# Paired statistics, shared-expert banks and identity products in a fused attention and expert layer

### What is the reference?

```python
x1 = x + layernorm(attn(layernorm(x)))
out = x1 + layernorm(experts(layernorm(x1)))

def attn(x):
    a = tanh(einsum('ble,hde->blhd', x, Wa) + Wa_b)
    b = einsum('ble,hde->blhd', x, Wb) + Wb_b
    # scan over l: h = a * h + b, giving hs
    Dx = x @ D_w.T + D_b
    out = (einsum('blhd,hkd->blhk', hs, C_w) + C_b) * Dx[:, :, None, :]
    out = ln(out, hn_g, hn_b)                        # per token and head
    z = (Dx + einsum('h,blhd->bld', head_w, out)) / 8 @ Wout.T + Wout_b
    u = z + ln(z, norm_g, norm_b)
    return (u + gelu(u @ F1.T + f1_b) @ F2.T + f2_b) @ proj.T + proj_b

def experts(x):
    shared = new_gelu(x @ Wfc_s + bfc_s) @ Wproj_s + bproj_s
    # softmax of x @ Wr, top 2 of 8 experts, gates normalised to 1
    routed = sum(gate[:, e:e+1] * (new_gelu(x @ Wfc[e] + bfc[e]) @ Wproj[e] + bproj[e])
                 for e in range(8))
    return shared + routed
```

### Which lines change?

- The statistics of two token tiles are taken by one instruction: it reads the two tiles' elements alternately, and its results for the even and the odd elements are then the results of the two tiles. The aggregation behind it and VectorE's arithmetic on the heads' variances are gone; GpSimd scales the sum of squares and adds epsilon.
- The heads that VectorE adds and those that GpSimd adds are no longer added to each other, but multiplied by `wout` one after the other into the same bank.
- For chunks 0 and 1 the routing and the shared expert use the blocks' banks `p_s` and `p_q`, and the next chunk's scaling no longer waits for the shared expert.
- At the end TensorE adds the shared part and the two routed parts by products with the identity, with twelve products of the bias row between that nothing reads; the banks feed statistics and normalisation directly, and result buffers are no longer reused.
- ScalarE applies one Gelu to a single column ahead of the feed-forward, and `ORDER` is another list.

```diff
+STIR = 12
 ...
+        fins = [pa, pb, pu, pv]
 ...
+        def last_bank(c, j):
+            return (p_s, p_q)[j % 2] if c < B - 2 else bank(c, j)
 ...
             def rstd(rs, mv, nm, var_ready, n, done):
-                shifted = nc.gpsimd.tensor_scalar(out=rs, in0=mv[:, :, 1], scalar1=EPS, scalar2=None, op0=ALU.add)
+                shifted = nc.gpsimd.tensor_scalar(out=rs, in0=mv[:, :, 2], scalar1=1.0 / P, scalar2=EPS, op0=ALU.mult,
+                                                  op1=ALU.add)
 ...
             def h_var(c, k):
-                pool.wait_ge(var_h, c * HH + k + 1)
+                pool.wait_ge(o_bn, c * H + PARTS[k][1])
+                link(nc.gpsimd.tensor_scalar(out=ve_h[:, half], in0=st_h[:, half, 2], scalar1=1.0 / P, scalar2=EPS,
+                                             op0=ALU.mult, op1=ALU.add))
 ...
             def scale(c, h):
-                        wait(pe, sh_sb, c)
-                        wait(pe, sg_sb, c * F)
+                        wait(pe, at_n, c)
 ...
             def z(c):
                 pe.wait_ge(whole, c + 1)
+                for t in range(T):
+                    nc.tensor.matmul(bank(c, 0)[:, tile(t)], o_t[:, c % 2, OWN[c][0], tile(t)],
+                                     w_nat[:, NATIVE_AT["wout", 0, 0], :], start=False, stop=False)
+                pe.wait_ge(summed, adds(c))
 ...
+                    if s == 0:
+                        pe.wait_ge(sh_sb, B - 2)
 ...
+            def fin_add(c):
+                if c == 0:
+                    pe.wait_ge(sh_sb, B)
+                    for k in range(B):
+                        nc.tensor.matmul(fins[k][:, :], ident(), sh[:, k, :, :].rearrange("p t e -> p (t e)"),
+                                         start=True, stop=False)
+                    for k in range(STIR):
+                        bias_row(p_s, 0, True)
+                pe.wait_ge(z_in[c], 16)
+                nc.tensor.matmul(fins[c][:, :], ident(), z_both[:, c, 0, :], start=False, stop=False)
+                nc.tensor.matmul(fins[c][:, :], ident(), z_both[:, c, 1, :], start=False, stop=True).then_inc(z_sum, 1)
 ...
+                nc.scalar.activation(early[:, :], con[:, C_ID:C_ID + 1], ACT.Gelu)
 ...
-            def stats(src, st, mv, ready):
-                for t in range(T):
-                    ins = nc.vector.bn_stats(out=st[:, t, :], in_=src(t))
-                link(ins)
-                for t in range(T):
-                    ins = nc.vector.bn_aggr(out=mv[:, t, :], in_=st[:, t, :])
+            def stats(src, mv, ready):
+                for k in range(0, T, 2):
+                    ins = nc.vector.bn_stats(out=mv[:, k:k + 2, :].rearrange("p z s -> p (z s)"),
+                                             in_=src(k).rearrange("p (z e) -> p e z", z=2))
                 ins.then_inc(ready, 1)
 ...
             def turn(c, h):
-                for t in range(T):
-                    ins = nc.vector.bn_stats(out=st_h[:, h0 * T + t * (h1 - h0) + h - h0, :], in_=pt[:, tile(t)])
+                for k in range(0, T, 2):
+                    ins = nc.vector.bn_stats(out=st[:, k:k + 2, h - h0, :],
+                                             in_=pt[:, two(k)].rearrange("p (z e) -> p e z", z=2))
 ...
-            def h_var(c, k):
-                me, m2e, mo, m2o = (st_h[:, half, n] for n in (1, 2, 4, 5))
-                v_tt(df_h[:, half], me, mo, ALU.subtract)
-                v_tt(sm_h[:, half], me, mo, ALU.add)
-                link(v_tt(m2_h[:, half], m2e, m2o, ALU.add))
-                link(v_tt(df_h[:, half], df_h[:, half], df_h[:, half], ALU.mult))
-                link(v_ts(df_h[:, half], df_h[:, half], 0.25, EPS, ALU.mult, ALU.add))
-                v_stt(ve_h[:, half], m2_h[:, half], 1.0 / P, df_h[:, half], ALU.mult, ALU.add).then_inc(var_h, 1)
 ...
             def scale(c, h):
-                if h == H - 1:
-                    dve.wait_ge(summed, adds(c))
-                    v_tt(acc[:, c % 2, :], acc[:, c % 2, :], heads_[:, own, :], ALU.add).then_inc(whole, 1)
+                    if h == OWN[c][-1]:
+                        ins.then_inc(whole, 1)
 ...
             def fin_sum(c):
-                    link(v_tt(total, z_both[:, c, 0, :], z_both[:, c, 1, :], ALU.add))
-                    link(v_tt(total, total, sh[:, c, :, :].rearrange("p t e -> p (t e)"), ALU.add))
-                stats(lambda t: total[:, tile(t)], st_b, mv_b[:, c % 2], var_o)
+                dve.wait_ge(z_sum, c + 1)
+                stats(lambda t: fins[c][:, two(t)], mv_o[:, c], var_o)
```

More of the change, by code:

```diff
@@ L84 @@
 ORDER = steps_of("""
[L85 to L124, removed]
@@ L125 @@
-    b_down:34 b_load:38 b_turn:37 b_up:36 b_out:32 b_down:35 b_out:33 b_turn:38 b_up:37 b_down:36 b_out:34 b_up:38
-    b_down:37 b_out:35 b_out:36 b_down:38 b_out:37 b_out:38 fin_add:0 fin_add:1 fin_sum:0 fin_add:2 fin_sum:1
-    fin_out:0 fin_add:3 fin_sum:2 fin_out:1 fin_sum:3 fin_out:2 fin_out:3
+    x_stats:0 x_norm:0 weights:0 weights:1 weights:2 x_turn:0 dx:0 selectors gate_a:0:0 gate_b:0:0 gate_a:0:1
+    gate_b:0:1 gate_a:0:2 weights:3 out:0:0 weights:4 x_stats:1 gate_b:0:2 gate_a:0:3 out:0:1 gate_b:0:3 turn:0:0
@@ new lines @@
+    gate_a:0:4 gate_b:0:4 out:0:2 gate_a:0:5 turn:0:1 gate_b:0:5 gate_a:0:6 out:0:3 turn:0:2 bias_thirds x_norm:1
+    gate_b:0:6 gate_a:0:7 weights:5 out:0:4 turn:0:3 gate_b:0:7 out:0:5 turn:0:4 x_turn:1 out:0:6 turn:0:5 dx:1
+    out:0:7 h_var:0:0 turn:0:6 bias_sum gate_a:1:0 gate_b:1:0 turn:0:7 gate_a:1:1 gate_b:1:1 h_var:0:1 acc_start:0
+    weights:6 out:1:0 h_pack:0:0 gate_a:1:2 h_pack:0:1 gate_b:1:2 acc_start:1 out:1:1 h_turn:0 scale:0:0 gate_a:1:3
+    scale:0:1 scale:0:2 scale:0:3 turn:1:0 scale:0:4 scale:0:5 gate_a:1:4 scale:0:6 turn:1:1 scale:0:7 gate_b:1:3
@@ new lines @@
+    out:1:2 gate_b:1:4 z:0 gate_a:1:5 u:0 gate_a:1:6 out:1:3 gate_b:1:5 u_turn:0 turn:1:2 gate_b:1:6 out:1:4
+    ffn_up:0 x_stats:2 gate_a:1:7 turn:1:3 gate_b:1:7 x_norm:2 x_stats:3 out:1:5 ffn_down:0 turn:1:4 x_turn:2
+    x_norm:3 proj:0 out:1:6 turn:1:5 dx:2 out:1:7 turn:1:6 h_var:1:0 attention:0 gate_a:2:0 gate_b:2:0 turn:1:7
+    gate_a:2:1 gate_b:2:1 gate_a:2:2 h_var:1:1 h_pack:1:0 gate_b:2:2 out:2:0 h_pack:1:1 gate_a:2:3 gate_b:2:3
+    gate_a:2:4 gate_b:2:4 h_turn:1 x1_norm:0 gate_a:2:5 scale:1:0 turn:2:0 out:2:1 scale:1:1 gate_b:2:5 gate_a:2:6
@@ new lines @@
+    scale:1:2 x1_turn:0 scale:1:3 gate_b:2:6 route:0 turn:2:1 gate_a:2:7 acc_start:2 gate_b:2:7 x_turn:3 x2_split:0
+    scale:1:4 rank:0 out:2:2 scale:1:5 dx:3 out:2:3 scale:1:6 scale:1:7 gate_a:3:0 sh_up:0:0 turn:2:2 out:2:4
+    place:0 z:1 gate_a:3:1 u:1 sh_up:0:1 sh_up:0:2 acc_start:3 turn:2:3 out:2:5 gate_b:3:0 u_turn:1 gate_b:3:1
+    turn:2:4 out:2:6 ffn_up:1 turn:2:5 ffn_down:1 gate_a:3:2 deal:0 h_var:2:0 proj:1 out:2:7 turn:2:6 gate_a:3:3
+    out:3:0 turn:2:7 attention:1 h_var:2:1 gate_b:3:2 sh_up:0:3 out:3:1 gate_b:3:3 h_pack:2:0 h_pack:2:1 x1_norm:1
@@ new lines @@
+    sh_down:0 out:3:2 h_turn:2 x1_turn:1 scale:2:0 route:1 x2_split:1 scale:2:1 gate_a:3:4 scale:2:2 gate_b:3:4
+    gate_a:3:5 scale:2:3 rank:1 deal:1 sh_up:1:0 place:1 turn:3:0 scale:2:4 out:3:3 gate_a:3:6 scale:2:5 turn:3:1
+    gate_b:3:5 slots:0 sh_up:1:1 out:3:4 sh_up:1:2 scale:2:6 turn:3:2 sh_up:1:3 scale:2:7 gate_b:3:6 sh_down:1
+    b_load:0 gate_a:3:7 gate_b:3:7 turn:3:3 out:3:5 z:2 turn:3:4 u:2 b_load:1 b_load:2 out:3:6 b_turn:0 b_load:3
+    b_turn:1 b_up:0 b_turn:2 turn:3:5 b_load:4 u_turn:2 out:3:7 turn:3:6 ffn_up:2 b_up:1 turn:3:7 h_var:3:0
@@ new lines @@
+    h_pack:3:0 h_var:3:1 b_load:5 ffn_down:2 h_pack:3:1 b_down:0 proj:2 b_turn:3 b_load:6 h_turn:3 b_up:2 b_down:1
+    b_out:0 scale:3:0 scale:3:1 attention:2 b_turn:4 scale:3:2 b_up:3 b_down:2 scale:3:3 scale:3:4 b_turn:5
+    x1_norm:2 b_up:4 b_down:3 scale:3:5 scale:3:6 x1_turn:2 b_out:1 b_turn:6 scale:3:7 b_out:2 b_up:5 b_load:7
+    b_load:8 route:2 x2_split:2 b_down:4 z:3 b_turn:7 deal:2 rank:2 b_up:6 b_down:5 sh_up:2:0 b_out:3 b_out:4
+    place:2 b_turn:8 b_up:7 u:3 sh_up:2:1 u_turn:3 b_down:6 slots:1 b_load:9 b_load:10 b_out:5 b_out:6 b_load:11
@@ new lines @@
+    ffn_up:3 sh_up:2:2 b_up:8 b_down:7 ffn_down:3 b_down:8 proj:3 b_out:7 b_turn:9 attention:3 sh_up:2:3 x1_norm:3
+    b_turn:10 b_up:9 sh_down:2 b_out:8 b_turn:11 b_up:10 b_load:12 b_down:9 x1_turn:3 b_turn:12 b_up:11 b_down:10
+    route:3 b_load:13 b_turn:13 b_out:9 x2_split:3 b_up:12 b_down:11 rank:3 sh_up:3:0 place:3 b_load:14 b_out:10
+    b_out:11 b_turn:14 b_up:13 b_load:15 b_down:12 b_turn:15 b_up:14 b_load:16 b_down:13 sh_up:3:1 b_turn:16 b_up:15
+    sh_up:3:2 deal:3 slots:2 b_out:12 b_down:14 b_up:16 b_down:15 b_load:17 sh_up:3:3 b_out:13 b_out:14 b_load:18
@@ new lines @@
+    b_load:19 b_down:16 sh_down:3 b_load:20 b_turn:17 b_turn:18 b_up:17 b_turn:19 b_up:18 b_down:17 b_load:21
+    b_out:15 b_turn:20 b_up:19 b_load:22 b_load:23 b_down:18 b_turn:21 b_up:20 b_load:24 b_down:19 b_load:25
```

(98 more changed lines are left out.)

60 lines of the change are left out of this document (19 added, 41 removed).

### Where does the old version spend its time?

How to read it: one execution, slowest core, us unless ns; L and a number is a source line. 1 busy time by engine, 2 the same in 40 slices (tenths; PEclk the granted TensorE clock), 3 DMA queues, 4 the chain that set the end, 5 groups by cost and what they waited for, 6 DMA issues and landing times.

```text
span 354.8 us, 5944 instructions
## 1 busy us (share of the span) xinstructions
PE 275.0 (77%) x1544; PEld 205.4 (58%) x1544; DVE 237.1 (67%) x813; ACT 184.4 (52%) x416; POOL 193.5 (55%) x226
## 2 busy tenths in 40 slices
PE   0798777789799868977988897888989899996000
PEld 0565434555468436634856665865878799996000
DVE  3589889998985989499889779952543122221274
ACT  2565243373676517256325756483577187886031
POOL 4899348314927831443764458566537544555452
PEclk9999999999999989999999999899999999999555
DMA  7699950000000000000332111025331567671612
GB/s 209 217 331 407 391 198 1 1 2 1 0 2 30 31 0 2 0 0 2 111 107 78 44 45 32 16 52 179 92 90 53 189 185 202 162 218 36 237 47 72
DMA packets 23219, 36.11 MB, mean 102 GB/s; under 512 B 3614, under 2 KB 13186, under 8 KB 23058
## 3 DMA queue, kind: packets, MB, share of 16 engines
q1 hardware_dynamic: 20914, 31.49, 28.2%
q0 software_dynamic: 2272, 4.24, 3.5%
HBM read 21.82 MB, written 14.34 MB: 102 GB/s over the span
## 4 chain that ended last, share of the span: by engine, by line
PE 33%; DVE 28%; POOL 13%; issue 10%; DMA 7%; ACT 6%; SPq 1%; DVEq 0%; ACTq 0%; POOLq 0%
DVE o_t L1045 6%; PE ps L847 6%; PE ps L867 4%; DVE o_t L1118 4%; PE ps L812 3%; POOL rs_h L561 3%; PE ps L685 3%; PE ps L756 3%; PE ps L647 3%; DVE st_h L1129 2%; DMA xs<-x_rows 2%; POOL x_rows L608 2%; DVE o_t L1051 2%; PE ps L641 2%; DVE tok L1051 2%
## 5 line engine op out<-in xcount | busy, mean ns | idle before, releaser
L617 POOL DMA_INDIRECT y_rows<-b_y,xs x39 | 38.9, 998 | 32.2 <-ACT b_y L1019 27.8
L1011 ACT ACTIVATE b_g<-ps,par 128x128 f32<-128x128 f32 x156 | 44.4, 369 | 15.9 <-PE ps L847 15.8
L1118 DVE TENSOR_TENSOR_SCAN o_t<-a_t,b_t 128x512 f32<-128x512 f32 x32 | 41.8, 1312 | 6.9 <-ACT b_t L948 6.9
L867 PE MATMUL ps<-e_dn,b_g 128*128 x312 | 42.1, 278 | 1.9 <-ACT b_g L1011 0.7
L847 PE MATMUL ps<-bx,w_raw 128*128 128x128 f32 x312 | 42.6, 280 | 0.7 <-ACT b_g L1011 0.6
L1045 DVE TENSOR_TENSOR b_yb<-ps,bdn 128x128 f32<-128x128 f32 x39 | 11.3, 290 | 47.3 <-PE ps L867 47.0
L867 PEld LDWEIGHTS ps<-e_dn,b_g 128*128 128x128 f32 x312 | 38.4, 191 | 3.9 <-issue 3.5
L685 PE MATMUL ps<-o_t,w_nat 128*128 128x512 f32 x64 | 34.7, 624 | 7.4 <-DVE o_t L1051 7.2
L847 PEld LDWEIGHTS ps<-bx,w_raw 128*128 128x128 f32 x312 | 38.9, 194 | 2.5 <-issue 1.7
L641 PE MATMUL ps<-xT_hi,w_hi 128*128 128x512 f32 x72 | 35.7, 496 | 4.8 <-DVE xT_lo L1045 1.6
L944 ACT ACTIVATE a_t<-ps,par 128x512 f32<-128x512 f32 x32 | 22.0, 687 | 33.4 <-PE ps L643 29.4
(11 more groups left out here) (239 smaller groups left out, 576.2 us busy)
## 6 DMA issues: line engine op xcount, KB each, us to landing
w_raw<-weights SPq DMA_DIRECT2D x45, 256.0 KB, 3.1
x_rows<-blank SPq DMA_DIRECT2D x16, 520.0 KB, 6.9
xs<-x_rows SPq DMA_DIRECT2D x39, 65.0 KB, 2.8
e_dn<-native SPq DMA_DIRECT2D x1, 2048.0 KB, 11.7
o_t<-y_rows SPq DMA_DIRECT2D x4, 512.0 KB, 4.8
x_all<-emb SPq DMA_DIRECT2D x4, 256.0 KB, 7.9
out<-a_t SPq DMA_DIRECT2D x4, 256.0 KB, 2.3
w_nat<-native SPq DMA_DIRECT2D x1, 640.0 KB, 3.8
```

The source lines that it names most:

```text
L617: nc.gpsimd.indirect_dma_start(out=y_rows, out_offset=bass.IndirectOffsetOnAxis(ap=xs[:, s % XS, E:E + 1].bitcast(u32), axis=0), in_=b_y[: ...
L867: ins = nc.tensor.matmul(dst, b_g[:, s % 2, tile(j)], e_dn[:, bass.ds(e * F + j, 1), :], start=(j == 0), stop=(j == F - 1))
L1011: nc.scalar.activation(b_g[:, s % 2, tile(j)], u_bank(s)[:, tile(j)], ACT.Gelu_apprx_tanh, bias=par[:, bass.ds(e * F + (FC_B + F + j), 1)] ...
L1118: nc.vector.tensor_tensor_scan(out=o_t[:, c % 2, h, :], data0=a_t[:, h % 2, :], data1=b_t[:, h % 2, :], initial=0.0, op0=ALU.mult, op1=ALU ...
```

### How long did it take before?

| what | before |
|---|---|
| median of 3 runs | 359.72 us (359.4 to 363.74) |
| profiled execution, time and span | 356.65 us, 354.8 us |
| TensorE matmul busy | 275.0 us (77%) |
| VectorE busy | 237.1 us (67%) |
| ScalarE busy | 184.4 us (52%) |
| GpSimd busy | 193.5 us (55%) |
| chain that ended last | PE 33%, DVE 28%, POOL 13%, issue 10%, DMA 7%, ACT 6% |

### Faster or slower?

The edit saved 6.1% of the run time.

The changed kernel takes 339.83 us (337.36 to 340.06) against 360.71 us in the same rounds: a ratio of 0.939, with a 95% interval of 0.932 to 0.947. The profiled execution's span fell from 354.8 to 338.1 us, by 16.7 us.

The account below looks back on a forecast made before the run. It took VectorE and TensorE to share the attention stretch's limit, and a GpSimd, VectorE and ScalarE relay to set the ending. 359.7 less 12 (front) and 5.7 (ending) gave near 342 us, range 331 to 353.

Parts of the forecast that it names:

- VectorE would lose some 20 us: Whole kernel: paired head statistics, dropped aggregations, dropped variance operations and four moved additions take some 20 us off VectorE.
- The 4 us for the paired head statistics: VectorE: 128 head statistics, 28.2 us, become 64 over twice the elements, an estimated 4 us gained.
- 12 us of that would be real in the front: Before the ending: 12 us counted as real, with chunks 0 and 1's shared expert out of the next scaling's way.
- The ending would give 4 to 6 us: Ending: identity products replace two or three additions per chunk; 347 against 351.2 us, 4 us gained, up to 6.
- the 10 us allowed: Ending: eight identity products, each at most 1.25 us at full clock, take up to 10 us from 333.1 us.
- instead of about 4: Ending: statistics, power, normalisation and addition follow the identity products for about 4 us.
- That long reads of distant elements might run at half rate: Paired statistics at half rate; with low clock for last products and TensorE's front order unchanged, 361 us; no separate chance.

Follow-up runs that it names:

- changed, with the old statistics and no blocked queue: Changed kernel with statistics taken tile by tile again, VectorE's variances right behind the last head needed, GpSimd's power left in its place: 346.92 us, ratio 0.967.

### Why was the prediction right in its size and wrong about the cause?

| kernel | time, us | ratio to before (95%) | chunk 0's sum to chunk 1's, us |
|---|---|---|---|
| before | 360.71 | 1 | 67.2 |
| changed | 339.83 | 0.939 (0.932 to 0.947) | 54.2 |
| changed, chunk 0's shared expert back ahead of chunk 1's scaling | 351.92 | 0.981 (0.975 to 0.986) | 66.6 |
| changed, with the old list of steps | 352.02 | 0.979 (0.970 to 0.988) | 67.7 |
| changed, with the old statistics and no blocked queue | 346.92 | 0.967 (0.959 to 0.976) | 56.2 |
| before, with the paired statistics alone | 352.61 | 0.978 (0.969 to 0.988) | 66.1 |
| changed, without the identity products | 339.72 | 0.946 (0.938 to 0.954) | 54.3 |

The kernel before took 357.2 to 360.7 us in the rounds of these runs, so the ratios are compared and not the times.

**The main cause.** The kernel became 20.9 us faster, from 360.7 to 339.8 us. Between a half and two thirds of the gain is the new list, which puts chunk 0's shared expert behind chunk 1's scaling; the banks that the change gives to it make that possible. With this shared expert and its routing put back ahead (and with them some steps of chunk 2, whose order was not tried alone), the ratio rose from 0.939 to 0.981, 351.9 us. The stretch between the sums of chunks 0 and 1, each the end of a chunk's products with `wout`, went back from 54.2 to 66.6 us (67.2 before), and the other stretches up to chunk 3's sum held no gain: from chunk 0's sum to chunk 3's it took 160.9 us, against 160.6 before and 148.4 after the change. In the changed kernel the next stretch takes the moved work up without growing: TensorE is busy 53.8 of 59.0 us in it, 50.3 of 59.1 before.

This price contains TensorE's clock. With the shared expert back ahead, the same 678 products between the sums of chunks 0 and 3 took 140.6 instead of 134.2 us, because the granted clock was lower (0.96 against 0.99); it fell in TensorE's waits or right behind them. So up to 6.4 of the 12.5 us that the run lost there may be clock; place and clock were not told apart. In the one stretch named, the clock of 0.97 accounts for an estimated 2.0 of 12.4 us.

The second cause, and as far as the runs show the rest but for the ending, is VectorE's shorter statistics: alone they gave a ratio of 0.978, and without them the changed kernel kept 0.967. The two parts nearly multiply: 0.978 times 0.967 is 0.946. The free banks, the lifted wait, the joined sums, the ending and the early Gelu, with the old list, together added nothing that can be measured to the statistics (0.979): an ending 3.3 us shorter stood against 3.0 us more from chunk 0's sum to chunk 3's; the joined sums and the Gelu were not tried alone.

**VectorE would lose some 20 us: right.** It lost 25.8 us, of which 5.5 us lie in the ending (12.76 us of its busy time there before, 7.29 after), so 20.3 us outside it. The 4 us for the paired head statistics were 4.2 us.

**12 us of that would be real in the front: right in size by luck, wrong in its reason.** The front up to the last expert block became 13.6 us shorter (it ends at 311.9 us instead of 325.5 us). The prediction took VectorE's lost work as the source, named the shared expert's move only as the condition under which it counts, and gave the new list no price of its own. This is the step that failed: the paired statistics with the old list gave 7.4 us of the whole time (360.0 to 352.6 in the same rounds), and the list, put at nothing, gave the rest. The prediction had read that TensorE was busy 53.2 of 64 us beside VectorE and that neither is worth its full length alone, and then counted VectorE alone. What mattered more was TensorE's work, moved out of the one stretch that it held up. Two errors of opposite sign met near 12.

**The ending would give 4 to 6 us, of which the sum took 5.7, through identity products in place of additions: mis-sized, and the reason was wrong.** From the landing of the first read to the last addition it gave 3.0 us. The eight products took 8.8 us, within the 10 us allowed, but 6.3 us followed them instead of about 4, because chunk 3's statistics end at 329.3 us and its power, normalisation and addition queue behind those of chunk 2. Without the products the time was 339.7 us, the same, and the ending kept 2.2 of the 3.0 us. Those 2.2 us do not come from the shorter statistics: with these alone the ending took 18.15 us, as before (18.14). There remain the separate buffers and the order of the last steps that goes with them, which were not told apart: before, chunk 2's sum began 8.0 us behind the landing, right behind chunk 0's last addition, whose buffer it reuses; without the products it began 5.2 us behind the landing, ahead of that addition.

**Why the products paid nothing.** The twelve idle products ran from 315.25 to 318.24 us at a granted clock of 1.00, and TensorE then stood idle until the read landed at 319.70 us. In the first 3.5 us from there the granted clock was 0.59 on average, between the levels of 1.2 and 2.4 GHz (0.50 from 321 to 323 us), and then 0.95. Stretches of the changed kernel:

```profile
315.20:318.30 3.10, 3.04 (x13) 2.12 (x12) 0.00 (x0) 0.00 (x0) 0.00 (x0) 1.00 0.41 82
319.70:323.20 3.50, 3.50 (x5) 1.54 (x6) 0.27 (x1) 0.00 (x0) 0.00 (x0) 0.59 0.88 361
323.20:328.60 5.40, 5.33 (x12) 2.01 (x10) 2.64 (x8) 1.80 (x5) 3.96 (x9) 0.95 0.00 0
```

From the first product's start to the next it took 1.28 us, then 1.71 us, and 0.86 us for the last ones. Yet only the first chunk's two products stand ahead of everything: its statistics start at 322.93 us. From there GpSimd begins a chunk's power every 2.1 to 2.4 us, while the last chunks' sums come 1.7 us apart. In both forms chunk 2's normalisation on ScalarE, its addition, and then chunk 3's normalisation and addition on VectorE stand at the end.

**That long reads of distant elements might run at half rate: they did not.** A paired statistic of the heads, read from PSUM, takes 417 ns on 256 elements, of which each lies 128 from the one read before or after it; one of 128 neighbouring elements takes 282 ns, so the second 128 cost 135 ns. That a VectorE instruction has a fixed cost, best spread over long operands, is stated for SBUF sources in the Trainium skill, "VectorE: DVE Perf Modes", section "The TRN2 errata — SBUF-src ops pay a fixed extra latency per instruction"; the trace agrees for statistics read from SBUF: 281 ns on 128 elements and 427 ns on 256 leave 135 ns that did not grow. The Trainium skill, "SBUF — State Buffer", section "Door 1: The DMA port swizzle", says that an access which leaves a 16-byte line of SBUF pays a penalty; here statistics read from SBUF over the same distance took 427 ns and those read from PSUM 420 ns, and with neighbouring elements 281 and 284 ns. The measurement decides: twice the elements cost 146 ns more from SBUF and 136 ns more from PSUM, so for these reads any penalty is within some 10 ns.

### What carries over to other kernels?

When engines share one fixed order of issue, lifting a wait or freeing a bank is not enough (with the old list it changed nothing that could be measured here), and the order is worth its price only where the moved work meets gaps: cut the span at the same events in both kernels, and the stretch that became shorter says where to look. An experiment that undoes one part inside an order tuned for the other form can block a queue and overstate that part two and a half times (0.073 of the time against 0.028 here); look for the one long wait in its trace before the run is believed. A faster operation in a relay whose end is set by another engine's queue gave nothing here.
